# A two-layer decoder on one core: signals by chunk and all rotary additions on GpSimd in the second cross attention

**Profiler page.** How to read it: one execution, slowest core, us unless ns; L and a number is a source line. 1 busy time by engine, 2 the same in 40 slices (tenths; PEclk the granted TensorE clock), 3 DMA queues, 4 the chain that set the end, 5 groups by cost and what they waited for, 6 DMA issues and landing times.

```text
span 2300.2 us, 31611 instructions
## 1 busy us (share of the span) xinstructions
PE 1889.3 (82%) x10980; PEld 936.8 (41%) x10980; DVE 1466.4 (64%) x2349; ACT 771.6 (34%) x1187; POOL 609.3 (26%) x419
## 2 busy tenths in 40 slices
PE   7998676589899997899985988888988678659980
PEld 3443343244344443555552334334433234435540
DVE  4558767778864435666666788888888753453327
ACT  3334345533223323454452222222222231324432
POOL 3200000029990022322210233233222100234433
PEclk9998888889999997999998999999999889769995
DMA  7312012213540000000010000000000111523325
GB/s 267 110 73 79 1 37 73 73 66 113 178 151 1 1 3 19 21 19 18 20 59 15 27 18 23 17 17 23 17 19 21 45 55 51 192 65 110 115 89 191
DMA packets 51589, 143.28 MB, mean 62 GB/s; under 512 B 8031, under 2 KB 15071, under 8 KB 47264
## 3 DMA queue, kind: packets, MB, share of 16 engines
q1 hardware_dynamic: 45248, 123.28, 15.5%
q0 software_dynamic: 6240, 18.62, 2.6%
HBM read 106.22 MB, written 31.20 MB: 60 GB/s over the span
## 4 chain that ended last, share of the span: by engine, by line
PE 46%; issue 26%; DVE 15%; POOL 6%; ACT 4%; DMA 2%; DVEq 0%; POOLq 0%; SPq 0%; ACTq 0%
PE banks L119 8%; PE banks L121 8%; PE banks L120 8%; POOL e_p L1743 5%; PE banks L951 3%; PE banks L949 3%; PE banks L1399 3%; PE banks L961 2%; PE banks L963 2%; DVE ch_lo L1039 1%; DVE bn_raw L140 1%; DVE resid L151 1%; PE banks L1365 1%; PE banks L1294 1%; DVE d_nmax L1545 1%
## 5 line engine op out<-in xcount | busy, mean ns | idle before, releaser
L1743 POOL TENSOR_TENSOR e_p<-e_p,e_t 128x512 f32<-128x512 f32 x128 | 159.9, 1271 | 431.2 <-DVE e_t L1987 431.2
L949 PE MATMUL banks<-xT_hi,wc 128*128 128x512 f16 x512 | 194.1, 379 | 2.9 <-DVE c_hid L1034 1.9
L951 PE MATMUL banks<-xT_lo,wc 128*128 128x512 f16 x512 | 194.0, 379 | 0.0
L1981 DVE TENSOR_TENSOR e_p<-banks,e_cos 128x512 f32<-128x512 f32 x192 | 130.9, 682 | 47.1 <-PE banks L121 46.9
L119 PE MATMUL banks<-eq_hi,ew_hi 128*128 128x512 f16 x256 | 97.9, 383 | 45.1 <-DVE e_t L1987 45.1
L1987 DVE TENSOR_TENSOR e_t<-banks,e_sin 128x512 f32<-128x512 f32 x192 | 130.6, 680 | 0.0
L1545 DVE TENSOR_REDUCE d_nmax<-banks 128x1 f32<-128x384 f32 (+1 forms) x192 | 88.0, 504 | 46.7 <-PE banks L1367 46.4
L1902 ACT ACTIVATE e_sm<-e_sm 128x512 f32<-128x512 f32 x32 | 20.1, 630 | 284.3 <-DVE e_sm L2007 284.3
L1039 DVE TENSOR_TENSOR ch_lo<-c_hid,ch_hi 128x512 f16<-128x512 f32 x64 | 85.6, 1338 | 43.8 <-ACT ch_hi L1005 43.8
L505 POOL TENSOR_SCALAR raw<-raw 128x2048 f32<-128x2048 f32 (+2 forms) x8 | 26.8, 3349 | 319.3 <-DMA raw<-wd 281.3
L1034 DVE SCALAR_TENSOR_TENSOR c_hid<-banks,tern,c_silu 128x512 f32<-128x512 f32 x64 | 47.8, 747 | 97.1 <-PE banks L951 93.6
(11 more groups left out here) (381 smaller groups left out, 4985.3 us busy)
## 6 DMA issues: line engine op xcount, KB each, us to landing
raw<-wc SPq DMA_DIRECT2D x24, 1024.0 KB, 4.8
e_raw<-we SPq DMA_DIRECT2D x48, 320.0 KB, 2.9
p_raw<-wf SPq DMA_DIRECT2D x16, 768.0 KB, 5.6
wsplit<-p_cut SPq DMA_DIRECT2D x16, 768.0 KB, 4.0
f_w<-wsplit SPq DMA_DIRECT2D x16, 768.0 KB, 6.3
f_back<-ybuf SPq DMA_DIRECT2D x8, 1024.0 KB, 12.9
xT_raw<-xT SPq DMA_DIRECT2D x4, 1024.0 KB, 16.5
wa_raw<-wa SPq DMA_DIRECT2D x4, 1024.0 KB, 10.4
```

Source lines behind the costliest of these rows:

```text
L949: nc.tensor.matmul(banks[:, w, :], wc[:, KC * w + k, bass.ts(e, P)], xT_hi[:, k, bass.ts(b, S)], start=k == 0, stop=False)
L951: last = nc.tensor.matmul(banks[:, w, :], wc[:, KC * w + k, bass.ts(e, P)], xT_lo[:, k, bass.ts(b, S)], start=False, stop=k == KC - 1)
L1743: nc.gpsimd.tensor_tensor(e_p[:, a, c, :], e_p[:, a, c, :], e_t2[:, c, :], ALU.add)\
L1981: nc.vector.tensor_tensor(e_p[:, a, c, :], banks[:, c, :], e_cos[:, c, :], ALU.mult).then_inc(e_rot, 1)
```

**Timings so far.**

| | before |
|---|---|
| median of three runs | 2300.53 us (2292.88 to 2303.16) |
| profiled execution: time, span | 2301.99 us, 2300.2 us |
| granted TensorE clock, mean | 0.93 |
| TensorE matmul busy | 1889.3 us (82%) |
| VectorE busy | 1466.4 us (64%) |
| ScalarE busy | 771.6 us (34%) |
| GpSimd busy | 609.3 us (26%) |
| from 1285 to 1820 us: TensorE, VectorE, ScalarE, GpSimd busy | 467.79, 442.14, 127.64, 154.92 us |
| from 1285 to 1820 us: granted clock | 0.99 |

**Reference program.**

```python
q_hk = (hidden_q @ Wq.T).reshape(Bv, Sv, H, K)
q_big = jnp.einsum('bshk,hkq->bshq', q_hk, w_kc_q)          # 384 wide for each head
q_big = q_big * cos_q + rotate_half(q_big) * sin_q
kv_r = kv_c * cos_k + rotate_half(kv_c) * sin_k
q_r = jnp.einsum('bshq,hqr->bhsr', q_big, W_qr)
k_r = jnp.einsum('bld,hdr->bhlr', kv_r, W_kr)
attn = softmax(jnp.einsum('bhsr,bhlr->bhsl', q_r, k_r))
ctx_c = jnp.einsum('bhsl,bld->bhsd', attn, kv_r)
ctx_lat = jnp.einsum('bhsd,hkd->bhsk', ctx_c, w_kc_kv)
return ctx_lat.transpose(0, 2, 1, 3).reshape(Bv, Sv, H * K) @ Wo.T
```

**Change tried.** Each of the four chunks of a wide product now adds one to its semaphore, where before the last chunk alone did. The rotation waits for the chunk that each of its products reads. The third addition moves from VectorE to GpSimd, and the counts of all waits follow. The arithmetic stays the same.

```diff
-        ROT = 2 * QC + 1
+        ROT = 2 * QC
...
             def add(n, a):
-                for c in range(QC - 1):
+                for c in range(QC):
                     pool.wait_ge(e_rot, ROT * n + 2 * c + 2)
                     nc.gpsimd.tensor_tensor(e_p[:, a, c, :], e_p[:, a, c, :], e_t2[:, c, :], ALU.add)\
                         .then_inc(e_pd, 1)
...
                     last = mm3(pe, banks[:, c, :], weights(hp % 2, 0, first, P), weights(hp % 2, 1, first, P),
                                eq_hi[:, a, :], eq_lo[:, a, :], True, True)
-                last.then_inc(e_big, 1)
+                    last.then_inc(e_big, 1)
...
             def scores(u):
-                pe.wait_ge(e_pd, 2 * (QC - 1) * (u + 1))
+                pe.wait_ge(e_pd, 2 * QC * (u + 1))
                 pe.wait_ge(e_rot, ROT * 2 * (u + 1))
...
             def rotate(u, a):
                 n = 2 * u + a
-                vec.wait_ge(e_big, n + 1)
                 if not isinstance(u, int) or u:
                     vec.wait_ge(e_s, u)
                 for c in range(QC):
+                    if c < 2:
+                        vec.wait_ge(e_big, 4 * n + 2 * c + 1)
                     nc.vector.tensor_tensor(e_p[:, a, c, :], banks[:, c, :], e_cos[:, c, :], ALU.mult).then_inc(e_rot, 1)
                     if above(n, 1):
-                        if c < QC - 1:
-                            vec.wait_ge(e_pd, (QC - 1) * (n - 1) + c + 1)
-                        else:
-                            vec.wait_ge(e_rot, ROT * n)
+                        vec.wait_ge(e_pd, QC * (n - 1) + c + 1)
+                    if c < 2:
+                        vec.wait_ge(e_big, 4 * n + 2 * c + 2)
                     nc.vector.tensor_tensor(e_t2[:, c, :], banks[:, QC - c, :], e_sin[:, QC - 1 - c, :], ALU.mult)\
                         .then_inc(e_rot, 1)
-                vec.wait_ge(e_rot, ROT * n + 2 * QC)
-                nc.vector.tensor_tensor(e_p[:, a, QC - 1, :], e_p[:, a, QC - 1, :], e_t2[:, QC - 1, :], ALU.add)\
-                    .then_inc(e_rot, 1)
```

**Effect.** The edit saved 2.6% of the run time.

| | before | after |
|---|---|---|
| median | 2301.14 us (4 runs) | 2239.59 us (4 runs, 2238.14 to 2241.19) |
| ratio after to before, 95% interval | | 0.9739 [0.9714, 0.9764] |
| span of the profiled execution | 2300.2 us | 2237.4 us |
| first matmul of this cross attention to the first of its output product | 602.31 us | 544.89 us |
| GpSimd busy, whole kernel | 609.3 us | 691.5 us |

The account below looks back on a forecast made before the run. TensorE was taken to bound the second cross attention; 40 us for banks, 2.5 for weights and 7 for keys, minus 4 for late scores, gave 45.5 us, from 2300.5 to about 2255 us, between 2243 and 2276.

Parts of the forecast that it names:

- the bank waits: TensorE's waits, before wide products, for banks VectorE's rotation has not read out: about 40 of 43.3 us would go.
- The start by chunk: With a signal per chunk, VectorE's rotation after the softmax scaling can start some 0.85 us sooner.
- the relief of VectorE: Dropping VectorE's own addition takes another 0.7 us off each rotation, so centring, exponentials and next query split come earlier.
- the keys' wait: TensorE's 7 waits for split keys, 15.8 us: about 1 us less each as centring ends sooner, 7 us.
- the weights' wait: TensorE's wait for split weights at the turn to new weights: 2.5 of 2.8 us would go.
- scores that start late: GpSimd's third additions, 81 us of work, stay nearly all hidden behind query products; 4 us charged for late scores.
- the strongest rival: Every unit's scores wait 1.27 us plus a signal, giving back some 45 us, about 2300 us; chance of same 0.05.

**Why the prediction had the direction and the mechanism right, and the size too small.**

The main cause: TensorE no longer stands still before the second wide product of a unit, whose banks VectorE's rotation used to read out too late. Those waits, 45.1 us by the profile's idle column and about 54 us by start-to-start distances, are down to 0.9 us, and an ordinary unit takes 14.72 us instead of 16.28.

- **Forecast and outcome.** The forecast was 45.5 us less, 2255 us in a range from 2243 to 2276. The kernel went from 2301.14 to 2239.59 us, 61.5 us less, and lies 3.4 us below the range. In the profiles 57.4 us of this lie in the second cross attention; 5.3 us lie ahead of it, in code that did not change, where five profiles differ by 7.2 us among themselves. Against 13 later runs of the kernel before, with a median of 2298.45 us, the gain is 58.9 us.

- **The term that was mis-sized: the bank waits.** I put the gain from them at about 40 us, as most of the 43.3 us of idle time; they gave 54.4. Idle time was the wrong measure of what they cost. A matmul of 512 columns shows 0.38 us from start to its modelled end, but the next one starts 0.216 us after it when nothing holds it up. Idle time counted from the modelled end thus leaves out some 0.16 us of every wait, 10 us over 64 waits. By starts the two waits of a unit cost 1.69 us where the idle column showed 1.36, and 32 units of 1.69 us are 54 us. The rest of the shortfall is smaller: the 43.3 us left out the first two of the 64 waits, which makes 45.1, and the forecast kept back 3 us for waits that would stay, of which 0.9 stayed. The Trainium skill, Perfetto Trace Analysis, section on the Tensor Engine instruction, says of these ends that the profiler estimates them rather than observing the drain. This trace fits that, with 0.38 against 0.216 us.

- **The start by chunk.** The claim that the rotation could start 0.85 us sooner, and that VectorE would after a few units be ready when the first chunk is, held and more: in an ordinary unit the rotation starts 0.88 us after the wide product's first matmul, where it was 2.80, and its first products waited 10.3 us for TensorE in all, where it was 46.9.

- **The two halves of the change.** The forecast used both without telling them apart. With the chunk signals alone the kernel took 2263.04 us, 35.4 less than before; with the third addition on GpSimd alone 2297.72 us, which is the same as before (ratio 0.9995 [0.9984, 1.0006]). So the relief of VectorE is worth nothing while the rotation waits for the last of four chunks: VectorE just waited 1.86 us there instead of 0.85, and the 5 us that it won at the keys went back in scores that waited for GpSimd. Once the signals come by chunk, VectorE's own loop is what holds TensorE up: with the chunk signals alone 38.2 of the 54.4 us of bank waits were gone, and the other 16.2 went with the addition. Between the profiles of that run and of the kernel after lie 23.7 us in this part. Some 6.6 of them are not VectorE's relief as forecast: with the chunk signals alone the granted clock fell to 1.2 GHz behind four of the seven waits for keys, each after 2.25 us in which TensorE stood still; after the whole change these waits were about 1.5 us and the clock stayed up.

- **Waits for keys and weights at new weights.** I credited 7 us for the keys' wait and got 15.8 - 10.7 = 5.1, since centring comes one addition sooner, about 0.7 us in each of 7 places. With the chunk signals alone it stayed at 15.7 us, with the addition alone moved it was 10.6, so this part is the addition's. I credited 2.5 us for the weights' wait and got 0.5: the split of the weights on VectorE (into a high and a low half), which ends it, grew from 0.81 to about 1.5 us there, against a forecast that left its length as it was.

- **GpSimd's third addition.** I charged 4 us for scores that start late. They start 0.15 us later in 21 units, 3.1 us, and 0.5 us later in the last. The charge was right, but the reason given for it, that the addition is nearly all hidden behind a whole query product, sounds safer than it is. With one more addition of 1.27 us ahead of the third, the scores waited 1.29 us in each of 24 units and the kernel took 2268.53 us, 28.9 more. GpSimd's addition and TensorE's query product end at the same moment; the strongest rival, that the scores of every unit wait for the whole addition, missed by little.

- **The sum as measured.** 54.4 us for the banks, 5.1 for the keys, 0.5 for the weights, less 3.6 for late scores, gives 56.4 of the 57.4 us. The other 1 us I have not put down to a single wait.

What stays open: why the code ahead of this part began it 5.3 us sooner in one profile than in the other, and why the clock fell behind some of the waits for keys with the chunk signals alone and behind none of the equal waits before. The runs show only that these vary.

**What to carry to other kernels.**

Read the cost of a TensorE wait as the distance between two starts, less the distance where nothing waits; where many short waits follow matmuls with modelled ends, the profile's idle column leaves a part of each out. Before work is moved from a busy engine, look at what that engine waits for next: here moving an addition gave nothing until the signal behind it came sooner, and the two together gave more than the sum of each alone. After such a move, compare the end of the moved work with the other thing its consumer waits for, since a tie means that the next move of this kind costs its full length.

**What the runs showed of the hardware.**

VectorE's split of the weights (its low half, a 128x640 operation with two operands in SBUF) took 0.81 us before the change, when no GpSimd addition ran beside it, and 0.81 us again with the chunk signals alone. After the change 32 of the 48 splits started while an addition of GpSimd was running. Thirty of these took 1.39 to 1.58 us, and all 32 ended 0.68 to 0.69 us after the end of that addition; the 16 others took 0.82 to 0.83 us. With the third addition alone moved, 30 took 1.57 to 1.58 us, again ending 0.68 to 0.69 us after the addition. In one unit after the change the split started at 1530.87 and ended at 1532.36, while GpSimd's additions ended at 1531.68:

```profile
1527.88 3.80 POOL L1743 TENSOR_TENSOR e_p<-e_p,e_t 128x512 f32<-128x512 f32 x3 [5.24 <-DVE e_t L1987]
```

So the split behaves as if it had waited for GpSimd's running addition to end. It goes the other way round too. With one more addition on GpSimd, the next addition starts while the split is running, and took 1.85 to 1.87 us instead of 1.27 in all 32 places, ending 1.12 to 1.13 us after the split. The split and that addition in one unit:

```profile
1500.05 1.49 DVE L1732 SCALAR_TENSOR_TENSOR ew_lo<-e_raw,ew_hi 128x640 f32 x1
```

```profile
1500.81 1.85 POOL L1746 TENSOR_TENSOR e_p<-e_p,e_t 128x512 f32<-128x512 f32 x1
```

The rotation's products, which read one operand from PSUM, kept 0.68 us beside the same additions. The Trainium skill, SBUF — State Buffer, section "Who interferes with whom", states that a VectorE instruction with two SBUF inputs contends with a GpSimd instruction that reads SBUF, and that one with at most one SBUF input, outside VectorE's two-port modes, does not. The traces agree, with 1.39 to 1.58 against 0.81 us, and 0.68 us unchanged.

In this kernel VectorE has room for the longer split in an ordinary unit: TensorE shows no wait for it there, only the 0.15 us ahead of the scores. That 0.15 us may well be the split's: the second rotation follows it without a wait and GpSimd's additions follow the rotation, so a split of 0.81 us would let the third addition end some 0.6 us sooner, before the query product does. This is an estimate from the rows after the change; it was not tried.
